# Value channels convolved on VectorE and all SiLUs on ScalarE in a gated delta stage

## The chip, the cores and the metric

The kernel runs on one core of a Trainium2 chip. Times are device microseconds (us) of one execution of the whole program; a profiled execution gives, beside its own time, a span from the first to the last instruction and a trace of every instruction of each engine. PE is TensorE's matmuls, PEld its weight loads, DVE is VectorE, ACT is ScalarE, POOL is GpSimd, SP is SyncE.

## The reference

The program is a chain of four blocks over x of shape (32, 256, 128). The first, a gated delta-rule attention with 16 heads of 64, is the one that changes:

```python
qkv = conv_general_dilated(cat(x@Wq, x@Wk, x@Wv).T, conv_w, padding=[(3, 0)], feature_group_count=3*KV)  # 4 taps
q, k, v = split(silu(qkv)); z = x @ Wz
q = l2norm(q) * 64**-0.5; k = l2norm(k)
def step(S, (qt, kt, vt, gt, bt)):
    S = S * exp(gt)
    S = S + k_t (v_t - k_t S) * b_t
    return S, q_t S
y = norm_w * rmsnorm(y) * silu(z);  out = y @ W_o
```

The rest (a top-1 expert layer, windowed attention, full attention with a top-2 expert layer) is the same before and after.

## The kernel before, in words

`delta_attention` works on 64 tiles of 128 rows: a tile holds 64 tokens of each of two sequences, and a sequence pair has four tiles in a row. The last three of every four carry a state S on from the tile ahead (`goes_on(t)`, line 741; "state tiles" below), the first of each four does not. The body of the hardware loop is eight tiles, unrolled, and each engine has its own program, written out by hand: the order in the source is the order of issue. PE fills PSUM banks that ACT and DVE empty; three rings (`NamedRing`, line 690) hold them: `proj` with 2 banks, `actb` with 4 (emptied by ACT), `dveb` with 2 (emptied by DVE). A fill waits until the bank's previous user is done, and `Uses` lists the order of users.

A tile's slot has two parts. In the **levels** a triangular 128x128 system per head is inverted in six steps: `join_a` (PE, line 1049) to a masked copy `yb` (DVE, line 1650), `join_t` (PE, 1061) to a copy into `T` (ACT, 1332), `join_tt` (PE, 1068) to a copy into `TT` (ACT, 1332); the last level is `join_last` (1079). Beside them run the solve steps r1 to r4 and o of the tile ahead (PE 1097 and 1087, DVE `correct`, 1599). In the **tail** come `query_squares` (962), the decay exponents (999, Exp on ACT 1290), for state tiles two products with the state, "ks" and "qs" (1142; DVE 1689 and 1699), the turned keys (979), the key-query products (1010; DVE `product`, 1577), the turned output (979, `turn_y`) and its projection (991).

The convolution is done in two ways. Queries are projected by channel (`query_chunks`, 952: eight f32 matmuls of 134 columns), and POOL applies their four taps on SBUF (`convolve`, 1401). Keys and values are projected per tap, with tap weights folded into `wc` (`taps`, 942): four f32 matmuls of 512 columns accumulate one bank, two banks for keys and two for values. The value taps stand between the level steps, some in halves of 256 columns. SiLU of keys, values and gates is a Tanh on ACT (`tanh_of`, 1248) and `(th + 1) * x` on DVE (`silu`, 1521); for queries Tanh on ACT (1261), DVE 1532, and a copy into `kqT` on ACT (1306, 1307).

The lines that matter most:

```python
def taps(b, src, ch, first, count, half=None):          # 935, PE
    mm = pe.matmul(bk[:, cols], src[:, j, :], w["wc"][:, j, ...])
def silu(b, ch, dst):                                   # 1515, DVE
    dve.scalar_tensor_tensor(dst, th[:, n % 2, :], 1.0, proj.banks[n % 2][:, :], ALU.add, ALU.mult)
```

Of the kernel before, what the change touches and what calls it, by code (L numbers as in the profile page):

```python
# [261 lines left out]
def delta_weights(ctx, nc, W_in, conv_w, wc):  # L262


    parts = 4
    n = 2 * KV // parts
# [4 lines left out]
    halved = ctx.enter_context(nc.semaphore("win_halved"))  # L271
# [8 lines left out]
    def sync_first(sp):  # L280
        for k in range(2):
            load(sp, k)

    def sync(sp):
        for k in range(2, parts):
            sp.wait_ge(used, TAPS * (k - 1))
            load(sp, k)

    def gpsimd(pool):
        half = 0  # L290
        for k in range(parts):
            pool.wait_ge(loaded[k % 2], 32 * (k // 2 + 1))
            if k * n >= KV:
                pool.tensor_scalar(win[:, k % 2, :], win[:, k % 2, :], 0.5, None, ALU.mult).then_inc(halved, 1)
                half += 1
                pool.wait_ge(halved, half)
# [5 lines left out]
    return sync_first, sync, gpsimd  # L302


# [369 lines left out]
class Uses:  # L674
# [7 lines left out]

    def at(self, t, name):
# [6 lines left out]
class NamedRing:  # L690
# [24 lines left out]

    def was_done(self, engine, b, t, name):
        engine.wait_ge(self.done.sem, self.done.at(b, self.uses.at(t, name)))
# [8 lines left out]
def delta_attention(nc, c, w, x_all, mr, gates, decay_rows, turns, sendings):  # L726
# [21 lines left out]

    def act_slot(t):
        names = ["x.0", "x.1"]  # L750
        for l in range(1, LEVELS - 1):
            names += [f"t.{l}.0", f"t.{l}.1"] + ["h"] * (l == 4) + [f"tt.{l}.0", f"tt.{l}.1"]
        return names + [f"tt.{LEVELS - 1}.0", f"tt.{LEVELS - 1}.1"] + ACT_D

    def dve_slot(t):
        names = ["a.0.0", "a.0.1"]
        for l in range(1, LEVELS):
            step = f"r{l}" if l < 5 else "o"
            names += [f"a.{l}.0", f"{step}.0", f"a.{l}.1", f"{step}.1"]
        state = goes_on(t)  # L760
        names += ["s.0", "s.1"] * state + ["sq"]
        return names + ["ks.0", "ks.1", "qs.0", "qs.1"] * state + DVE_D

    QP = [f"qp.{i}" for i in range(PAIRS // 2)]
    TAIL = ["y.0", "y.1"]
    ACT_D = ["ex.0", "ex.1", "k.0", "k.1"] + QP[0:2] + TAIL + QP[2:]
    DVE_D = [f"kq.{i}" for i in range(4)] + ["out"]
    KK = ["k0", "k1"]

    with ExitStack() as ctx:  # L770
# [3 lines left out]
        def signal(name, per):  # L774
# [8 lines left out]
        th = sb("th", [P, 2, 512])  # L783
        qp = sb("qp", [P, PAIRS, NB * (LEAD + BS)])
        qa = sb("qa", [P, PAIRS, P])
        qt = sb("qt", [P, PAIRS, P])

# [10 lines left out]
        kqT = sb("kqT", [P, PAIRS, 2, P])  # L798
        kqe = [sb(f"kqe{t}", [P, H0, 2, BS]) for t in range(TPB)]
        mTb = sb("mTb", [P, H0, P], BF16)  # L800
# [17 lines left out]
                         Uses(KK + KK + ["v0"], [["v1", "z0", "z1"] + KK + ["v0"]] * U, ["z0", "z1"]))  # L818
        actb = NamedRing(ctx, nc, "to_act", bank[2:6],
                         Uses(["h0"] + QP + ["h1"] + ACT_D, [act_slot(t) for t in range(U)], ["x.0", "x.1"] + TAIL))  # L820
        dveb = NamedRing(ctx, nc, "to_dve", bank[6:8],
                         Uses(["sq"] + DVE_D, [dve_slot(t) for t in range(U)],
# [5 lines left out]
        th_ready = signal("th_ready", proj.uses.per)  # L828
# [4 lines left out]
        qt_ready = signal("qt_ready", 2 * U)  # L833
        qs_ready = signal("qs_ready", 2 * U)
        q_ready = signal("q_ready", U)
        q_kept = signal("q_kept", U)
        sq_o = signal("sq_o", U)
# [60 lines left out]
        def _(sp):  # L898
# [14 lines left out]
            with sp.Fori(0, turns) as b:  # L913
                for t in range(U):
                    lone_wait(sp, actb.full.sem, actb.full.at(b, actb.uses.at(t - 1, "ex.1")), sp_passed)
# [10 lines left out]
        def _(pe):  # L926
# [8 lines left out]
            def taps(b, src, ch, first, count, half=None):  # L935


                cols = slice(0, 512) if half is None else slice(half * 256, half * 256 + 256)
                at = {"k": 0, "v": 2}[ch[0]] + int(ch[1])
                bk = proj.fill(pe, b, ch) if first == 0 else proj.banks[(proj.filled - 1) % 2]  # L940
                for j in range(first, first + count):
                    mm = pe.matmul(bk[:, cols], src[:, j, :], w["wc"][:, j, at * 512 + cols.start:at * 512 + cols.stop],  # L942
                                   start=(j == 0), stop=(j == TAPS - 1 and half != 0))
                if first + count == TAPS and half != 0:
                    mm.then_inc(proj.full.sem, 1)

            def query_chunks(b, i):

                bk = actb.fill(pe, b, f"qp.{i}")
                for two in range(2):  # L950
                    ch = 2 * i + two
                    mm = pe.matmul(bk[:, two * 256:two * 256 + NB * (LEAD + BS)], w["wq"][:, ch * P:(ch + 1) * P],
                                   hT[:, :, :].rearrange("p s n -> p (s n)"), start=True, stop=True)
                mm.then_inc(actb.full.sem, 1)

# [9 lines left out]
            def gate_tap(b, ch, half=None):  # L965
                at = int(ch[1])
                cols = slice(0, 512) if half is None else slice(half * 256, half * 256 + 256)
                bk = proj.banks[(proj.filled - 1) % 2] if half == 1 else proj.fill(pe, b, ch)
                mm = pe.matmul(bk[:, cols], hTz, w["wz"][:, at * 512 + cols.start:at * 512 + cols.stop], start=True,
                               stop=True)  # L970
                if half != 0:
                    mm.then_inc(proj.full.sem, 1)
# [29 lines left out]
            def products(b, hb):  # L1002

                banks = dveb.fill(pe, b, f"kq.{2 * hb}", banks=2)
# [2593 lines left out]
```

## Time and profile before

| | us |
|---|---|
| runs shown: median (lowest to highest) | 5835.81 (5833.74 to 5838.77) |
| the profiled execution: own time | 5841.28 |
| its span | 5838.3 |
| delta stage's 64 tiles, from decay to decay | 163.3 to 3339.4 |
| busy over the span: PE, PEld, DVE, ACT, POOL | 5122.9, 3860.2, 3577.0, 2858.5, 2679.6 |
| mean granted clock of TensorE | 0.936 |

The profile is of one execution. Busy times overlap between engines, and a merged row of the timeline (x8, x64) starts with its first instruction; the step to the next row of the same engine is what the group costs a busy engine, while its own length holds the end of the last instruction too. An f32 matmul shows as two records.

### The profile page before, as it was taken

What the parts mean: (1) busy time and instruction counts of PE and PEld (TensorE: products, weight loads), DVE (VectorE), ACT (ScalarE), POOL (GpSimd) and SP (SyncE); (2) the same over time, 40 slices, a digit from 0 to 9 for tenths busy, and PEclk for the clock granted to TensorE, in tenths of its full rate; (3) what the DMA queues carried; (4) which work ended last, traced back from release to release, by engine and by line L of the source; (5) the groups of instructions that cost most, each with busy time, mean ns of one, the idle gap of its engine ahead of it and who ended that gap; (6) DMA issues with size and microseconds to landing.
All of it is one profiled execution on the core that took longest, in us unless ns stands there. A gap on an engine that the chain in (4) does not pass through costs nothing. (4 is left out here: it accounts for less than half of the span.)

```text
span 5838.3 us, 206335 instructions
## 1 busy us (share of the span) xinstructions
PE 5122.9 (88%) x78381; PEld 3860.2 (66%) x78382; DVE 3577.0 (61%) x7018; ACT 2858.5 (49%) x5746; POOL 2679.6 (46%) x3029
## 2 busy tenths in 40 slices
PE   4899999999999999999999966779997899996696
PEld 3666666666776666666666755656665666665596
DVE  6666666666666666666666665454445666666544
ACT  1555555555555555555555511523333445443275
POOL 5666666666666666666666632410001100004653
PEclk9999999999999999999999977989999899996598
DMA  4000000000000000000000012210000000001124
GB/s 115 21 25 22 25 25 26 25 25 26 25 25 26 25 24 24 25 26 25 24 24 25 25 38 50 67 27 0 0 0 2 1 0 0 0 0 50 50 69 132
DMA packets 126316, 167.38 MB, mean 29 GB/s; under 512 B 33016, under 2 KB 110880, under 8 KB 123052
## 3 DMA queue, kind: packets, MB, share of 16 engines
q1 hardware_dynamic: 94924, 123.07, 7.1%
q0 software_dynamic: 14080, 26.64, 1.4%
q10 hardware_dynamic: 16640, 8.39, 0.7%
q8 instruction: 460, 7.54, 0.5%
q14 instruction: 212, 1.74, 0.1%
HBM read 118.84 MB, written 105.69 MB: 38 GB/s over the span
## 5 line engine op out<-in xcount | busy, mean ns | idle before, releaser
L942 PE MATMUL bank<-wc,shifted 128*128 128x512 f32 (+1 forms) x2344 | 1073.4, 579 | 11.5 <-issue 8.2
L942 PEld LDWEIGHTS bank<-wc,shifted 128*128 128x128 f32 x2344 | 411.2, 197 | 298.8 <-issue 285.9
L1332 ACT ACTIVATE TT<-bank 128x512 bf16<-128x512 f32 x640 | 367.7, 594 | 361.3 <-PE bank L1068 248.1
L1419 POOL TENSOR_TENSOR qa<-qa,qt 128x512 f32<-128x512 f32 x390 | 487.6, 1271 | 34.8 <-POOL qt L1414 34.8
L1097 PE MATMUL bank<-X,kqe 64*64 64x64 f32 x12480 | 447.2, 221 | 41.5 <-DVE rb L1604 19.5
L1414 POOL TENSOR_TENSOR qt<-qp,cq 128x256 f32<-128x256 f32 x780 | 459.4, 620 | 23.2 <-POOL qa L1419 23.2
L1097 PEld LDWEIGHTS bank<-X,kqe 64*64 64x64 f32 x12480 | 399.6, 134 | 87.9 <-issue 78.1
L1650 DVE TENSOR_TENSOR yb<-bank,masks 128x512 bf16<-128x512 f32 x512 | 352.0, 687 | 163.7 <-PE bank L1049 163.7
L1332 ACT ACTIVATE T<-bank 128x512 bf16<-128x512 f32 x512 | 287.2, 595 | 252.2 <-PE bank L1061 250.3
L3315 DVE TENSOR_REDUCE mxp_full<-bank_full 128x2 f32<-128x512 f32 x524 | 325.7, 685 | 112.6 <-PE bank_full L3064 112.6
L1806 POOL IOTA ids_l1m<- 128x128 int32 x1 | 0.2, 245 | 764.1 <-ACTq L146 764.1
L1049 PEld LDWEIGHTS bank<-T,mTb 128*128 128x128 bf16 x5120 | 202.6, 97 | 211.5 <-ACT T L1332 81.0
L1441 POOL TENSOR_TENSOR z<-z,o_rows 128x1024 f32<-128x1024 f32 x66 | 155.8, 2361 | 390.8 <-DVE z L1521 390.8
L1455 POOL TENSOR_SCALAR_AFFINE_SELECT kqe<-kqe 128x512 f32<-128x512 f32 x260 | 171.5, 660 | 328.0 <-DVE kqe L1577 298.8
L3233 ACT ACTIVATE pr_full<-bank_full 128x512 f32<-128x512 f32 x516 | 266.4, 603 | 97.5 <-PE bank_full L3093 97.5
L2826 POOL MEMSET ob<- 128x128 f32 x1 | 0.2, 204 | 656.3 <-POOLq L2939 656.3
L1049 PE MATMUL bank<-T,mTb 128*128 128x64 bf16 x5120 | 258.9, 194 | 48.0 <-ACT T L1332 48.0
L1604 DVE TENSOR_TENSOR rb<-v,bank 128x512 bf16<-128x512 f32 x260 | 178.3, 686 | 116.7 <-PE bank L1097 116.7
L1248 ACT ACTIVATE th<-bank 128x512 f32<-128x512 f32 x391 | 232.6, 595 | 25.1 <-PE bank L942 12.6
L3312 DVE TENSOR_REDUCE mxp_win<-bank_win 128x4 f32<-128x508 f32 x264 | 163.0, 682 | 110.3 <-PE bank_win L3055 110.3
L1414 POOL TENSOR_TENSOR qa<-qp,cq 128x256 f32<-128x256 f32 x260 | 153.6, 622 | 162.3 <-DVE TT L1592 158.7
L1592 DVE TENSOR_TENSOR TT<-mTb,mask 64x1024 bf16<-64x1024 bf16 x130 | 101.4, 780 | 204.3 <-ACT mTb L1297 202.3
(545 smaller groups left out, 12813.5 us busy)
## 6 DMA issues: line engine op xcount, KB each, us to landing
sent_l0f<-blank_l0f SPq DMA_DIRECT2D x64, 528.0 KB
sent_l1m<-blank_l1m SPq DMA_DIRECT2D x64, 528.0 KB
xin<-sent_l1m SPq DMA_DIRECT2D x139, 66.0 KB
taken_l1m<-back_l1m SPq DMA_DIRECT2D x16, 512.0 KB, 8.6
xin<-sent_l0f SPq DMA_DIRECT2D x75, 66.0 KB, 1.9
x_sb<-in_L_attn_x_dram SPq DMA_DIRECT2D x32, 128.0 KB, 2.8
cw_stage<-in_L_attn_conv_w_dram SPq DMA_DIRECT2D x4, 1024.0 KB, 6.2
x_rows<-x_sb ACTq DMA_DIRECT2D x8, 512.0 KB, 11.9
```

Source lines behind the costliest of these rows:

```text
L942: mm = pe.matmul(bk[:, cols], src[:, j, :], w["wc"][:, j, at * 512 + cols.start:at * 512 + cols.stop], start=(j == 0), stop=(j == TAPS - 1 ...
L1049: mm = pe.matmul(bk[:, i * HALF:(i + 1) * HALF], mTb[:, hh, :], left(T[:, hh, :], l), start=True, stop=True)
L1097: mm = pe.matmul(bk[of(s), i * D0:(i + 1) * D0], a[of(s), hh, :], X[of(s), hh, :], start=True, stop=True)
L1248: nc.scalar.activation(th[:, n % 2, :], proj.banks[n % 2][:, :], ACT.Tanh, scale=1.0 if ch[0] == "v" else 0.5).then_inc(th_ready.sem, 1)
L1332: nc.scalar.activation(dst, bk[:, :].rearrange("p (h a u) -> p h a u", h=8, u=1 << l), ACT.Copy).then_inc(actb.done.sem, 1)
L1414: ins = pool.tensor_tensor((qt if n else qa)[:, H, of(s)], qp[:, H, at:at + BS], tap, ALU.mult)
L1419: ins = pool.tensor_tensor(qa[:, H, :], qa[:, H, :], qt[:, H, :], ALU.add)
L1455: pool.affine_select(out=v, in_=v, compare_op=ALU.not_equal, fill=1.0, base=-s * BS, pattern=[[0, HALF_H], [-1, BS]], channel_multiplier=1 ...
L1604: ins = dve.tensor_tensor(rb[:, hs, :], v2[:, hs, :], bk, ALU.subtract)
L1650: dve.tensor_tensor(group(yb, G), bk[:, :].rearrange("p (a n) -> p a n", n=HALF), c["masks"][:, l, :].unsqueeze(1).to_broadcast([P, 8, HAL ...
L3233: nc.scalar.activation(pr[0:KEYS, u % 2, i, :], bk[0:KEYS, :], ACT.Exp, scale=SCALE).then_inc(st.done.sem, 1)
L3315: dve.tensor_reduce(mxp[:, 2 * first:2 * first + 2, at], bk[:, :].rearrange("p (s k) -> p s k", s=2), AX, ALU.max).then_inc(sc.done.sem, 1)
```

## The change

Values are no longer convolved on PE. Like queries, they are projected by channel (`value_chunks`: eight f32 matmuls of 134 columns with the plain weights `wv`); ACT copies the rows into `vp` and writes the last tap, scaled per channel, into `va` (`value_rows`: four copies and eight scaled copies of 128x128); DVE adds the other three taps (`value_taps`: 24 operations of 128x128 a tile, 12 for each half of the channels, scalar per channel); PE turns the eight 128x128 blocks back (`turn_v`), and ACT's SiLU takes them from the bank. All SiLUs become one ACT instruction each (function Silu in place of Tanh), so DVE's `silu` and `silu_q` and ACT's copies of queries go. Turned keys and queries (`kqT`) and the bf16 matrix `mTb` get two buffers. The solve steps of a tile ahead are packed: r1 and r2 at level 1, r3 at level 2, r4 and o at level 3; the state update at level 4; decay exponents and turned keys move from the tail into levels 4 and 5; `query_squares` moves from the head of the tail to its end. DVE's taps stand behind the last masks (first half) and among the last products (second half).

The diff, cut to what is spoken of below:

```diff
@@ tables @@
-    ACT_D = ["ex.0", "ex.1", "k.0", "k.1"] + QP[0:2] + TAIL + QP[2:]
-    DVE_D = [f"kq.{i}" for i in range(4)] + ["out"]
+    VP_AT = {2: VP[0:2], 3: VP[2:4]}
+    ACT_D = QP[0:2] + TAIL + QP[2:]
+    DVE_D = ["kq.2", "kq.3", "sq", "out"]
+    STEPS_AT = {1: "r1", 2: "r3", 3: "r4"}
@@ tensor, the loop @@
-                    taps(b, shifted[t % 2], "v0", 2, 2)
+                    gate_tap(b, "z0")
                     level_zero(b, t, 0)
                     level_zero(b, t, 1)
                     solve(b, t, "x", 0)
                     solve(b, t, "x", 1)
-                    taps(b, shifted[t % 2], "v1", 0, 2)
+                    gate_tap(b, "z1")
                     for l in range(1, LEVELS):
                         for G in range(2):
-                            if l == 2 and G == 1:
-                                taps(b, shifted[t % 2], "v1", 3, 1, 0)
                             join_a(b, t, l, G)
                             if l > 1:
                                 join_tt(b, t, l - 1, G)
...
+                            if l in STEPS_AT:
+                                solve(b, t, STEPS_AT[l], G)
+                        if l == 4 and goes_on(t):
+                            state(b, t)
                         if l == LEVELS - 1:
-                            actb.was_done(pe, b, t, "h")
-                            taps(b, shifted[t % 2], "k0", 0, 4)
-                            if goes_on(t):
-                                state(b, t)
+                            turn_k(b, t)
...
                         if l <= 2:
-                            taps(b, shifted[t % 2], "v1", l + 1, 1, 1)
+                            turn_v(b, t, l - 1)
+                        if l in VP_AT:
+                            value_chunks(b, 2 * l - 4)
+                            value_chunks(b, 2 * l - 3)
+                        for step in {1: ["r2"], 3: ["o"]}.get(l, []):
+                            solve(b, t, step, 0)
+                            solve(b, t, step, 1)
                         if l == 4:
+                            decay(b, t, 0)
+                            decay(b, t, 1)
                             turn_h(b, t + 2, "h")
-                            gate_tap(b, "z1", 1)
-                    query_squares(b, t + 1)
-                    decay(b, t, 0)
-                    decay(b, t, 1)
                     if goes_on(t):
                         from_state(b, t, 0, "ks")
-                        taps(b, shifted[t % 2], "k1", 0, 2)
-                        from_state(b, t, 1, "qs")
+                    actb.was_done(pe, b, t, "h")
+                    taps(b, shifted[t % 2], "k0", 0, 4)
                     decayed(b, t)
@@ scalar @@
+            def value_rows(b, i):
+                bk = actb.empty(act, b, f"vp.{i}")
+                own = bk[:, :].rearrange("p (a n) -> p a n", a=2)[:, :, 0:NB * (LEAD + BS)]
+                nc.scalar.activation(vp[:, 2 * i:2 * i + 2, :], own, ACT.Copy)
+                for two in range(2):
+                    ch = 2 * i + two
+                    ins = nc.scalar.activation(by_seq(va[:, ch, :]),
+                                               own[:, two, :].rearrange("p (s n) -> p s n", s=NB)[:, :, LEAD:],
+                                               ACT.Copy, scale=w["cv"][:, ch, LEAD:TAPS])
+                ins.then_inc(actb.done.sem, 1)
...
                         if l == 4:
-                            tanh_of(b, "z0")
+                            decays(b, t)
                             h_to_sbuf(b, t + 2, "h")
+                        if l == 5:
+                            squares_o(b, t)
+                            silu_q(b, t + 1)
+                            keys_turned(b, t)
@@ gpsimd @@
-            def convolve(b, f):
+            def convolve(b, f, beside=None):
...
+                    if n == 1 and beside:
+                        beside()
@@ vector @@
+            def value_taps(b, f, half, j):
+                for ch in range(4 * half, 4 * half + 4):
+                    n = V_TAPS * f + 4 * (TAPS - 1) * half + 4 * j + ch % 4
+                    if j:
+                        dve.wait_ge(va_taps.sem, va_taps.at(b, n - 3))
+                    own = by_seq(va[:, ch, :])
+                    tap = vp[:, ch, :].rearrange("p (s n) -> p s n", s=NB)[:, :, j:j + BS]
+                    dve.scalar_tensor_tensor(own, tap, w["cv"][:, ch, j:j + 1], own, ALU.mult, ALU.add
+                                             ).then_inc(va_taps.sem, 1)
...
+                        if l == 2:
+                            scale_k(b, t)
...
+                    sum_squares_o(b, t)
+                    actb.was_done(dve, b, t, VP[3])
+                    for j in range(TAPS - 1):
+                        value_taps(b, t + 1, 0, j)
+                    actb.was_full(dve, b, t, f"tt.{LEVELS - 2}.1")
+                    odd_columns()
                     decayed(b, t)
```

Three places show what the scheduling amounts to. First, ScalarE in levels 4 and 5 of a tile, before (T and TT are the solution and its transpose, th a Tanh, hT the next input tile):

```order
L1332 ACTIVATE T<-bank 128x32x16 [waits to_act_full]
...
L1248 ACTIVATE th<-bank 128x512 [waits proj_done,proj_full]
...
L1234 ACTIVATE hT<-shifted 128x2x3 [waits kept_ready,to_act_full]
L1235 ACTIVATE hT<-bank 128x2x64
...
L1237 ACTIVATE shifted<-hT 128x512 [waits hT_ready]
...
L1332 ACTIVATE TT<-bank 128x32x16 [waits to_act_full]
```

The same place after the change (ex is the exponential of the decays):

```order
L1352 ACTIVATE T<-bank 128x32x16 [waits to_act_full]
...
L1308 ACT_TABLE_LOAD
L1308 ACTIVATE ex<-bank 128x512 [waits to_dve_done]
...
L1308 ACTIVATE ex<-bank 128x512 [waits to_dve_done,to_act_full]
...
L1247 ACTIVATE hT<-shifted 128x2x3 [waits kept_ready]
L1248 ACTIVATE hT<-bank 128x2x64
...
L1250 ACTIVATE shifted<-hT 128x512 [waits hT_ready]
...
L1352 ACTIVATE TT<-bank 128x32x16 [waits to_act_full]
...
L1301 ACTIVATE sqT<-o_rows 128x1024 [waits ss_k]
...
L1281 ACT_TABLE_LOAD
L1281 ACTIVATE kqT<-kqT 128x4x128 [waits qa_ready]
```

Two table loads have come in, and the first stands with both exponentials and the next tile's rows ahead of the level-4 copies into TT. Second, VectorE in the tail of a state tile, before (X takes "ks", o_rows takes "qs", kqe the products):

```order
L1549 TENSOR_REDUCE ss<-sqT 128x16 [waits sq_o]
...
L1689 TENSOR_TENSOR X<-bank,gate_eg_all 128x8x64
...
L1692 TENSOR_TENSOR v<-v,X 128x1024 [waits to_dve_done]
...
L1699 TENSOR_TENSOR o_rows<-bank,gate_eg_all 128x8x64 [waits to_dve_full]
...
L1521 SCALAR_TENSOR_TENSOR k<-th,bank 128x512 [waits th_ready]
L1554 TENSOR_TENSOR z<-z,fs 128x1024 [waits f_ready,oz_ready]
...
L1577 TENSOR_TENSOR kqe<-bank,ex 128x4x128 [waits to_dve_full]
```

and after:

```order
L1722 TENSOR_TENSOR X<-bank,gate_eg_all 128x8x64
...
L1726 TENSOR_TENSOR v<-v,X 128x1024 [waits proj_done]
L1575 TENSOR_REDUCE ss<-sqT 128x16 [waits sq_o]
...
L1554 SCALAR_TENSOR_TENSOR va<-vp,cv,va 128x128 [waits to_act_done]
L1554 SCALAR_TENSOR_TENSOR va<-vp,cv,va 128x128 x3
...
L1554 SCALAR_TENSOR_TENSOR va<-vp,cv,va 128x128 [waits va_taps]
...
L1635 COPY T<-identb 128x1024 [waits to_act_full]
...
L1596 TENSOR_TENSOR kqe<-bank,ex 128x4x128 [waits to_dve_full]
...
L1606 TENSOR_TENSOR o_rows<-bank,gate_eg_all 128x8x64 [waits to_dve_full]
...
L1580 TENSOR_TENSOR z<-z,fs 128x1024 [waits f_ready,oz_ready]
```

The first two products now come ahead of "qs", and twelve taps and the copy of odd columns stand between "ks" and them. Third, PE in level 5 and the tail of a tile without a state, before:

```order
L942 MATMUL bank<-wc,shifted 128x512 [waits proj_done]
L942 MATMUL bank<-wc,shifted 128x512 x3
...
L1079 MATMUL bank<-TT,last 128x64 [waits to_act_done]
...
L962 MATMUL bank<-pick,sqT 128x16 [waits to_dve_done,sq_q]
...
L999 MATMUL bank<-rows_m,rows_w 128x512 [waits to_act_done,decay_rows_in1]
...
L979 MATMUL bank<-ident,k 128x128 [waits to_act_done]
...
L1010 MATMUL bank<-kqT 64x128 [waits to_dve_done]
```

and after:

```order
L1087 MATMUL bank<-identb,T 128x64 [waits to_act_done]
...
L992 MATMUL bank<-ident,k 128x128 [waits to_act_done]
...
L1098 MATMUL bank<-TT,last 128x64 [waits to_act_done]
L1098 MATMUL bank<-TT,last 128x64 x7
...
L944 MATMUL bank<-wc,shifted 128x512 [waits proj_done]
L944 MATMUL bank<-wc,shifted 128x512 x3
...
L1026 MATMUL bank<-kqT 64x128 [waits to_act_done,to_dve_done]
```

The 512-column matmuls that stood ahead of the last join now stand behind it.

## Rows read from the trace of the kernel before

**Rows 1.** The page's part 1; busy us by engine, 1000 to 1400 us; the decay line.

```profile
PE 5122.9 (88%) x78381; PEld 3860.2 (66%) x78382; DVE 3577.0 (61%) x7018; ACT 2858.5 (49%) x5746; POOL 2679.6 (46%) x3029
...
1000.00:1400.00 400.00, 378.62 (x6384) 276.35 (x6383) 265.84 (x398) 228.24 (x409) 255.29 (x284) 0.98 0.08 25
...
L999 PE MATMUL bank<-rows_m,rows_w x130: 375/377/634, 163.3 to 3339.4; 118*128 118x512 bf16 x130
```

**Rows 2.** PE's timeline over four tiles; columns: start us, length us, engine, line, operation.

```profile
1002.67 1.94 PE L962 MATMUL bank<-pick,sqT 128*128 128x16 f32 x16
...
1012.75 1.09 PE L979 MATMUL bank<-ident,z 128*128 128x128 f32 x8 [1.13 <-DVE z L1554]
...
1019.52 1.88 PE L942 MATMUL bank<-wc,shifted 128*128 128x512 f32 x4
...
1070.42 1.88 PE L942 MATMUL bank<-wc,shifted 128*128 128x512 f32 x4
...
1101.67 1.96 PE L962 MATMUL bank<-pick,sqT 128*128 128x16 f32 x16 [0.22 <-DVE S L1678]
...
1152.61 1.96 PE L962 MATMUL bank<-pick,sqT 128*128 128x16 f32 x16 [0.22 <-DVE S L1678]
...
1163.57 1.18 PE L952 MATMUL bank<-hT,wq 128*128 128x134 f32 x8
1164.59 1.04 PE L979 MATMUL bank<-ident,z 128*128 128x128 f32 x8
1165.55 1.10 PE L1010 MATMUL bank<-kqT 64*64 64x128 f32 x32
...
1171.10 1.88 PE L942 MATMUL bank<-wc,shifted 128*128 128x512 f32 x4
1172.82 0.64 PE L1037 MATMUL bank<-identb,mTb 128*128 128x64 bf16 x16
...
1179.88 0.68 PE L942 MATMUL bank<-wc,shifted 128*128 128x256 f32 x2
1180.39 0.40 PE L1049 MATMUL bank<-T,mTb 128*128 128x64 bf16 x8
...
1200.77 1.94 PE L962 MATMUL bank<-pick,sqT 128*128 128x16 f32 x16
```

**Rows 3.** ACT's timeline: a table load ahead of the stage, and level 4 of a tile.

```profile
101.54 1.28 ACT L498 ACT_TABLE_LOAD   x1
102.83 1.06 ACT L498 ACTIVATE gate_tmp<-gate_tmp 128x1024 f32<-128x1024 f32 x1
...
1043.32 0.21 ACT L1234 ACTIVATE hT<-shifted 128x6 f32<-128x6 f32 x1 [0.90 <-POOL x_sb L1494]
...
1044.26 1.07 ACT L1332 ACTIVATE TT<-bank 128x512 bf16<-128x512 f32 x2
```

**Rows 4.** DVE's timeline: small operations ahead of the stage, and the tail of a state tile.

```profile
88.46 1.14 DVE L526 TENSOR_SCALAR gate_h<-x_sb,mr 128x128 f32 x4 [0.37 <-issue]
...
1103.67 0.17 DVE L1538 COPY ss<-bank 128x16 f32<-128x16 f32 x1 [1.45 <-PE bank L962]
...
1104.89 1.21 DVE L1549 TENSOR_REDUCE ss<-sqT 128x16 f32<-128x1024 f32 x1
1106.02 1.28 DVE L1689 TENSOR_TENSOR X<-bank,gate_eg_all 128x512 f32<-128x512 f32 x2
1107.33 1.23 DVE L1692 TENSOR_TENSOR v<-v,X 128x1024 f32<-128x1024 f32 x1
```

**Rows 5.** Busy us and granted clock (0.50), 2 us at a state tile's "ks".

```profile
1054.00:1056.00 2.00, 2.00 (x30) 1.37 (x25) 2.00 (x4) 1.27 (x3) 1.73 (x1) 0.50 0.09 16
```

**Rows 6.** Timeline ahead of the loop: an operation of DVE beside one of POOL, and its usual length.

```profile
154.89 2.48 POOL L1419 TENSOR_TENSOR qa<-qa,qt 128x512 f32<-128x512 f32 x2 [0.18 <-POOL qt L1414]
...
156.85 1.08 DVE L1532 SCALAR_TENSOR_TENSOR qa<-qt,qa 128x512 f32<-128x512 f32 x1 [7.21 <-ACT qt L1261]
...
L1532 DVE SCALAR_TENSOR_TENSOR qa<-qt,qa 128x512 f32<-128x512 f32 x98 | 63.0, 685 | 0.0
```

More of the change, by code:

```diff
@@ L681, in __init__, with first @@
         self.all = ahead + [n for s in slots for n in s] + behind
+    def first(self, name):
+        return self.all[:self.ahead].index(name) + 1
     def at(self, t, name):
@@ L963, in query_squares, with gate_tap @@
                 mm.then_inc(dveb.full.sem, 1)
-            def gate_tap(b, ch, half=None):
+            def gate_tap(b, ch):
                 at = int(ch[1])
[L967 to L972, printed above, removed]
+                bk = proj.fill(pe, b, ch)
+                pe.matmul(bk[:, :], hTz, w["wz"][:, at * 512:(at + 1) * 512], start=True, stop=True
+                          ).then_inc(proj.full.sem, 1)
             def turn_heads(b, src, name):
@@ L1150, in _ @@
                 query_chunks(0, i)
+            for i in range(PAIRS // 2):
+                value_chunks(0, i)
             for ch in KK:
@@ new lines, in past_output @@
+            def past_output(b, t):
+                E = bass.ds(b * U + t, 1)
+                dve.wait_ge(oz_ready.sem, oz_ready.at(b, tail(t)))
+                dve.wait_ge(sq_o.sem, sq_o.at(b, tail(t)))
+                for half in range(2):
+                    hs = slice(half, None, 2)
+                    bk = dveb.empty(dve, b, f"qs.{half}")
+                    dve.tensor_tensor(o[:, hs, :], bk[:, :].rearrange("p (a n) -> p a n", n=D0),
+                                      gate("eg", E)[:, hs, :], ALU.mult).then_inc(dveb.done.sem, 1)
@@ L1627, in _ @@
             dve.wait_ge(zeroed, 2)
-            for ch in KK:
-                silu(0, ch, k2)
+            dve.wait_ge(actb.done.sem, actb.done.at(0, 1 + len(QP) + len(VP)))
+            for half in range(2):
+                for j in range(TAPS - 1):
+                    value_taps(0, 0, half, j)
             sum_squares_k(0, 0)
-            silu_q(0, 0)
-            squares_by_token(0, 0)
             scale_k(0, -1)
@@ new lines, in _ @@
+                        if l == 4:
+                            if goes_on(t):
+                                dve.wait_ge(S_ready.sem, S_ready.at(b, carried(t - 1)))
+                                for s in range(NB):
+                                    bk = dveb.empty(dve, b, f"s.{s}")
+                                    dve.tensor_tensor(S[:, s, :, :], S[:, s, :, :],
+                                                      bk[:, :].rearrange("p (k n) -> p k n", n=D0),
+                                                      ALU.add).then_inc(dveb.done.sem, 1)
```

407 lines of the change are left out of this document (188 added, 219 removed).

## Prediction

> **What bounds the kernel now.** I read the page's busy line first, then the busy times of one stretch of the delta stage, then PE's own timeline. Over the span PE is busy 88%; between 1000 and 1400 us it is 378.6 of 400 us, DVE 265.8, POOL 255.3, ACT 228.2 [rows 1]. Decay matmuls stand once a tile, and 64 tiles lie between the first at 163.3 and the last at 3339.4 us: 49.6 us each [rows 1]. So the stage takes 3176 of 5838 us and PE bounds it, but only by a little: it idles 5%, and each idle piece waits for a copy of ACT or DVE. An instruction taken from PE pays only until the ring through ACT and DVE becomes the longer way.
>
> The timeline gives the price of a tile by kind, between starts of query_squares (L962) and of the next tile's first value taps [rows 2]. Tail of a state tile: 1152.61 to 1171.10, 18.49 us; of a tile without, 1002.67 to 1019.52, 16.85. Levels: 1070.42 to 1101.67, 31.25 with a state update; 1171.10 to 1200.77, 29.67 without. So a state tile takes 49.74, one without 46.52, four of them (three and one) 48.94 on average. The remaining 0.68 of the 49.62 goes to the clock: in some state tiles TensorE has 1.2 GHz (0.50) behind query_squares and "ks", with PE busy throughout [rows 5]; the tile that starts at 1101.67 takes 50.94 to 1152.61, where 49.74 are to be had [rows 2].
>
> **The change, part by part.**
>
> *PE's work.* Two full value taps cost 1.72 us (1171.10 to 1172.82), and a tile has three such pairs; a half of 256 columns costs 0.51 (1179.88 to 1180.39), and there are four [rows 2]. Together 7.2. In their place come eight matmuls of 134 columns, 1.02 for four (1163.57 to 1164.59), and eight transposes, 0.96 (1164.59 to 1165.55) [rows 2]: 3.0. PE gains **4.2 us a tile**, 269 us over 64, if nothing else changes.
>
> *Wait at levels 4 and 5, new.* PE's last join needs the level-4 copies into TT. On ACT there now stand ahead of them, behind the last copy into T: a table load, 1.28 [rows 3]; two exponentials at 0.5 each, as a step of two copies (1.07 for two) shows; the next tile's rows, 0.94 (1043.32 to 1044.26) [rows 3]; then two copies, 1.07. That is 4.3, with two latencies 4.6. PE has ready for this time a join, two transposed joins, the turned keys and the last join itself, 2.2 by the steps of those groups. The four taps of a key bank, 3.5 us at the 1.72 a pair above, which covered this place, now come behind the last join. So PE waits **2.4 us** in every tile. The table loads: the one in rows 3 starts 0.01 behind the operation ahead of it and the next starts 0.01 behind its end, so I take 1.28. The Trainium skill (ScalarE: Activation LUTs, What ACT_TABLE_LOAD costs) puts about 1.38 us of drain on top of 1.28 at each change of set; by it the wait would be 3.8 and the stage 88 us longer. No drain shows in the trace. The second load stands ahead of the queries' SiLU and ends before PE has done the key taps.
>
> *Wait for VectorE ahead of "qs", new.* "qs" needs the two banks of the first products. DVE can start on "ks" only when PE has filled it, and then has in this order: X, 1.31 (1106.02 to 1107.33); v, and the sum of squares, 1.13 each (1104.89 to 1106.02) [rows 4]; twelve taps; odd columns, 0.63; two products, 1.3. A tap is an operation of 128x128 with a scalar per channel, which the trace does not have in this form. Nearest is gate_h, 128x128 with two such scalars: 1.14 for four, a step of 0.27 [rows 4]. Bounds: 0.17 (a copy of 16 elements [rows 4]) and 0.33 (the length of one gate_h alone, 1.14 less three steps of 0.27, were each to wait for the one ahead). At 0.27 the twelve cost 3.2 and DVE's list 8.8. PE meanwhile has four key taps, 16 products and four query matmuls, 5.7 us. It waits 3.1 in a state tile, where it waited 0.6 before: **+2.5**, and with PSUM latencies +2.7. With no "qs" in the other tiles their taps are covered, since DVE is idle behind the last masks; there PE's 1.13 wait for the gated output [rows 2] goes as well, because the sum of squares now comes ahead of the products.
>
> *Levels.* Value taps filled waits between level steps. Gate taps, turned values and value projections take most of those places, and packing r2 and o adds 0.5 of stall at levels 1 and 3. My placing of every group of PE, ACT and DVE by the steps in the rows puts a state tile at 50.6 (49.74 - 4.2 + 2.4 + 2.7, no change within the levels) and one without at 43.8 (46.52 - 4.2 + 2.4 - 1.1, and 0.2 stall). Average 48.9: **the gain is eaten up**.
>
> *Clock.* It fell behind stretches of many small matmuls. After the change such a stretch, with 2.4 us of idle time in it, runs from the state update to the key taps in every tile. I expect 1.2 GHz in most of them, over the key taps: 1.7 us lost in tiles without a state; in state tiles the wait for DVE absorbs it but for 0.5 at "ks". That is 0.8 a tile against 0.68 now: +0.1.
>
> *DVE beside POOL.* The scaling of keys, two SBUF operands of 1024 elements, moves from the tail into level 2, beside POOL's convolution. An operation with two SBUF operands took 1.08 us beside POOL and 0.685 on average [rows 6]. Taken at that ratio the scaling loses up to 0.7, and about half shows at the next join: +0.3 (bounds 0 and 0.7).
>
> *No cost.* POOL keeps its work; rsqrt moves into the convolution, which ends 22 us behind its start, where queries are wanted at 31: covered by 9 us, and 9 late it would stall products. DMAs: one 512 KB load more and 1.25 MB less ahead of the stage, where DVE is the last to finish. The first tile's taps, projections and table loads add some 4 us once.
>
> *Sum.* Per tile 48.9 + 0.8 + 0.3 = 50.0 against 49.6: +0.4, times 64 is +26, plus 4: **+30 us**. The profiled execution has 5841.3, which makes 5871; the median of the runs lies 5.5 lower, so I predict **5866 us**.
>
> **Rivals.**
>
> *The waits stay covered (faster).* If a tap takes 0.17 the twelve cost 2.0 instead of 3.2 (-0.9 a tile averaged), the clock stays up because PE's columns come in longer runs (-0.8), and POOL takes nothing from DVE (-0.3): 2.0 less per tile, 128 us, 5738. Half of that, the likelier outcome, is 5800. For it: PE's work is certain to fall by 4.2, my waits are placed by hand, and a lead of 1 us on ACT or DVE at one place would remove most of a wait. It decides when both new waits together stay below 4 us in a state tile. Against: before, the same engines already made PE wait 5% with much filler.
>
> *The clock falls a second time (much slower).* PE now idles 3.1 us at one piece ahead of "qs". If 1.2 GHz is granted behind it, the key taps there, 1.72, take twice as long, in state tiles: 1.7 x 48 = +82, 5948. The Trainium skill (TensorE: Matmul & The Clock Gate, HAM oscillation) says that waits between bursts let the gate close, so each burst starts cold. For it: the granted clock already falls in this stage. Against: in rows 5 it fell with PE busy, and rose again under 512-column taps.
>
> *Nothing moves.* The gain and the waits balance, as they do but for 0.4 in my sum.
>
> **How the numbers follow.** A measurement of this kernel tells about 0.2%, 12 us, from no change. My forecast, slower by 12 to 75 us: 0.35. Within 12: 0.15. The faster rival: 0.36. The clock rival, or a drain at each table load: 0.14. Both signs hold much, so the likeliest case's own range is 5850 to 5910. The range leaves out about a tenth on either side: 5745 (the faster rival at its full size) to 5955 (the clock rival). Faster 0.36, same 0.15, slower 0.49.
>
> **What would show it.** Right: PE's busy time in a 400 us stretch falls from 379 to about 340, with the tile period near 50; PE idle 2 to 3 us behind ACT's TT copies ahead of the last join, and about 3 ahead of "qs" with DVE's product as releaser; value taps of DVE at a step near 0.27; a table load of 1.28 twice a tile on ACT; the scaling of keys above 1.3 us. Wrong: a period below 48.5 with "qs" hardly waiting (the taps are cheap or start earlier); a clock of 1.00 throughout the levels and tail; or 0.50 over the taps behind "qs". The sum is wrong as a whole if idle time sits in levels 1 to 3 instead.

## The result, and the profile after

The changed kernel takes **5943.99 us** (median of three runs, 5934.96 to 5947.38) against 5835.81: 1.0182 times the time before, 95% interval 1.0159 to 1.0205. It is slower by 108 us. The forecast was slower by 30; the time lies inside the stated range, near its upper end, so the size of the loss needs an explanation that the forecast did not have. The profiled execution is the fastest of the three; its span of 5933.2 us is 94.9 above that of the kernel before.

The page's part 1 and the same stretch of 400 us as in [rows 1] (us busy by PE, weight loads, DVE, ACT, POOL, then granted clock):

```profile
PE 4910.6 (83%) x78517; PEld 3853.3 (65%) x78518; DVE 3709.2 (63%) x8058; ACT 3163.3 (53%) x6527; POOL 2745.1 (46%) x3019
...
1000.00:1400.00 400.00, 341.55 (x6278) 269.61 (x6281) 273.60 (x506) 261.25 (x499) 262.35 (x281) 0.97 0.08 25
```

PE's busy time falls from 378.6 to 341.6 us, as foreseen, and PE now idles 15% of the time, nearly three times as much as before. The granted clock falls by a hundredth here, and from 0.98 to 0.96 over 1000 to 2230 us. PE's timeline from the end of one state tile's levels to the next tile, with idle time and releaser in brackets:

```profile
1046.61 1.85 PE L978 MATMUL bank<-pick,sqT 128*128 128x16 f32 x16
...
1072.54 1.16 PE L1146 MATMUL bank<-X,kd 64*64 64x64 f32 x64 [0.65 <-DVE yb L1688]
...
1077.13 0.41 PE L1087 MATMUL bank<-identb,T 128*128 128x64 bf16 x8 [1.27 <-ACT ex L1308]
...
1078.54 0.66 PE L992 MATMUL bank<-ident,k 128*128 128x128 f32 x4 [0.27 <-ACT shifted L1250]
...
1079.86 1.16 PE L1158 MATMUL bank<-S,kqT 64*64 64x64 f32 x64
1080.95 3.70 PE L944 MATMUL bank<-wc,shifted 128*128 128x512 f32 x8
1084.58 1.10 PE L1026 MATMUL bank<-kqT 64*64 64x128 f32 x32
1085.61 1.18 PE L954 MATMUL bank<-hT,wq 128*128 128x134 f32 x8
1090.09 1.99 PE L1158 MATMUL bank<-S,kqT 64*64 64x64 f32 x64 [3.29 <-DVE kqe L1596]
1092.00 2.73 PE L944 MATMUL bank<-wc,shifted 128*128 128x512 f32 x4
...
1099.26 1.85 PE L978 MATMUL bank<-pick,sqT 128*128 128x16 f32 x16
```

Two waits are new: 1.27 us, released by ACT's exponentials, and 3.29 us ahead of "qs", released by DVE's product. Behind the second, "qs" takes 1.99 us where "ks" took 1.16, and two key taps (x4) 2.73 where the next two take 1.88: this is the clock. Two tiles on it fell behind the first wait too (columns: stretch, us, PE busy, granted clock, share of DMA engines, GB/s):

```profile
1178.63:1180.63 2.00, 1.56 (x27) 1.00 0.38 118
1180.63:1182.63 2.00, 1.07 (x12) 0.91 0.35 152
1182.63:1184.63 2.00, 1.92 (x21) 0.50 0.00 0
1184.63:1186.63 2.00, 2.00 (x70) 0.73 0.03 8
1186.63:1188.63 2.00, 2.00 (x6) 1.00 0.00 0
```

DVE in that tile, ahead of "qs", and ACT at levels 4 and 5, from the timeline:

```profile
1189.06 1.22 DVE L1575 TENSOR_REDUCE ss<-sqT 128x16 f32<-128x1024 f32 x1
1190.19 3.23 DVE L1554 SCALAR_TENSOR_TENSOR va<-vp,cv,va 128x128 f32<-128x128 f32 x12
1193.34 0.73 DVE L1635 COPY T<-identb 128x1024 bf16<-128x1024 bf16 x1
1193.96 1.28 DVE L1596 TENSOR_TENSOR kqe<-bank,ex 128x512 f32<-128x512 f32 x2
```

```profile
1179.53 1.28 ACT L1308 ACT_TABLE_LOAD   x1
1180.83 1.08 ACT L1308 ACTIVATE ex<-bank 128x512 f32<-128x512 f32 x2
...
1184.78 1.28 ACT L1281 ACT_TABLE_LOAD   x1
1186.07 1.15 ACT L1281 ACTIVATE kqT<-kqT 128x512 f32<-128x512 f32 x2
```

Summed over the 24 tiles between 1000 and 2230 us of each trace (us a tile; idle time is counted in pieces above 0.15 us; the clock is what is left of PE's busy time over that of the tiles in which no stretch was at 1.2 GHz):

| | before | after | change | forecast |
|---|---|---|---|---|
| period | 49.7 | 51.2 | +1.5 | +0.4 |
| PE's idle time | 2.5 | 7.0 | +4.6 | +4.5 |
| PE's work at full clock | 46.4 | 42.5 | -3.9 | -4.2 |
| lost to the clock | 0.8 | 1.7 | +0.9 | +0.1 |

1.5 times 64 tiles is 96 us, which is what the two spans differ by. The forecast's idle time is its waits (2.4, 2.7 in three tiles of four, -1.1 in the fourth) with 0.3 for the scaling of keys. The waits had been foreseen to 0.1 us in sum. The clock had not.

The changed kernel's trace has 27 stretches at 1.2 GHz in these 24 tiles, and each begins in a wait or just behind one: 15 at the 3.3 us ahead of "qs" (of 18 such waits), 12 at the 1.27 us at level 4 (of 24). The kernel before has 12, all of another kind: each begins at "ks", with PE idle 0.22 us in the 5 us ahead of it. PE there (stretch, us, PE busy, granted clock, share of DMA engines, GB/s):

```profile
1049.50:1051.50 2.00, 1.78 (x56) 1.00 0.00 0
1051.50:1053.50 2.00, 2.00 (x39) 1.00 0.00 0
1053.50:1055.50 2.00, 2.00 (x53) 0.51 0.09 16
```

So the 0.9 is a difference: the twelve that came with PE busy are gone, and 27 at waits have come.

### The profile page after: what moved, and what is told of

It is laid out like the page before. It is cut to its first block and busy times, and to the rows that moved or that the text cites. A ratio compares the mean times of both kernels' runs of the same rounds, so it can differ in the third digit from the quotient of the medians.

```text
span 5933.2 us, 208808 instructions
## 1 busy us (share of the span) xinstructions
PE 4910.6 (83%) x78517; PEld 3853.3 (65%) x78518; DVE 3709.2 (63%) x8058; ACT 3163.3 (53%) x6527; POOL 2745.1 (46%) x3019
## 5 line engine op out<-in xcount | busy, mean ns | idle before, releaser
L944 PE MATMUL bank<-wc,shifted 128*128 128x512 f32 x1056 | 545.8, 653 | 2.6 <-ACT shifted L1250 2.6
L1442 POOL TENSOR_TENSOR qt<-qp,cq 128x256 f32<-128x256 f32 x780 | 522.7, 701 | 11.8 <-POOL kqT L1447 11.8
L1447 POOL TENSOR_TENSOR kqT<-kqT,qt 128x512 f32<-128x512 f32 x390 | 488.7, 1274 | 34.8 <-POOL qt L1442 34.8
L1554 DVE SCALAR_TENSOR_TENSOR va<-vp,cv,va 128x128 f32<-128x128 f32 x1560 | 488.1, 383 | 0.5 <-ACT va L1272 0.4
L1485 POOL TENSOR_SCALAR_AFFINE_SELECT kqe<-kqe 128x512 f32<-128x512 f32 x260 | 197.2, 759 | 379.7 <-DVE kqe L1596 350.5
L944 PEld LDWEIGHTS bank<-wc,shifted 128*128 128x128 f32 x1056 | 205.1, 211 | 193.0 <-issue 181.3
L1321 ACT ACTIVATE mTb<-kqe 64x512 bf16<-64x512 f32 x260 | 163.3, 628 | 210.1 <-POOL kqe L1485 205.4
L1158 PE MATMUL bank<-S,kqT 64*64 64x64 f32 x6144 | 143.3, 258 | 156.2 <-DVE kqe L1596 156.2
L1087 PE MATMUL bank<-identb,T 128*128 128x64 bf16 x4096 | 205.1, 193 | 81.2 <-ACT ex L1308 81.2
L1238 ACT ACTIVATE X<-bank 128x512 f32<-128x512 f32 x262 | 142.3, 594 | 242.3 <-PE bank L992 151.2
```

The source lines that it names most:

```text
L944: mm = pe.matmul(bk[:, :], src[:, j, :], w["wc"][:, j, at * 512:(at + 1) * 512], start=(j == 0), stop=(j == TAPS - 1))
L1087: mm = pe.matmul(bk[:, i * HALF:(i + 1) * HALF], T[:, G * 8 + i, :], right(c["identb"][:, :], l), start=True, stop=True)
L1442: ins = pool.tensor_tensor((qt if n else qa)[:, H, of(s)], qp[:, H, at:at + BS], tap, ALU.mult)
L1447: ins = pool.tensor_tensor(qa[:, H, :], qa[:, H, :], qt[:, H, :], ALU.add)
L1485: pool.affine_select(out=v, in_=v, compare_op=ALU.not_equal, fill=1.0, base=-s * BS, pattern=[[0, HALF_H], [-1, BS]], channel_multiplier=1 ...
L1554: dve.scalar_tensor_tensor(own, tap, w["cv"][:, ch, j:j + 1], own, ALU.mult, ALU.add).then_inc(va_taps.sem, 1)
```

## Experiments

Theories: **A**, the loss is PE's wait for DVE ahead of "qs", its wait behind ACT's table load, and a clock that falls behind both; **B**, DVE, POOL and ACT as a whole bound the tile, so that work moved is paid elsewhere; **C**, the clock falls behind short matmuls whatever PE waits for, as the prediction had it. Ratios are to the kernel before on the same chip.

| kernel | us | ratio, 95% interval |
|---|---|---|
| changed | 5944.0 | 1.0182 (1.0159 to 1.0205) |
| e1_taps | 5835.3 | 0.9992 (0.9983 to 1.0002) |
| e2_decays | 5737.5 | 0.9820 (0.9802 to 0.9839) |
| e3_both | 5745.9 | 0.9842 (0.9826 to 0.9859) |
| e4_filled | 5860.6 | 1.0036 (1.0022 to 1.0050) |
| e5_no_load | 5831.4 | 0.9988 (0.9978 to 0.9998) |
| e6_thin_taps | 5804.3 | 0.9943 (0.9926 to 0.9961) |
| e7_before_half_v | 5771.6 | 0.9889 (0.9871 to 0.9907) |
| e8_ahead | 5656.3 | 0.9699 (0.9681 to 0.9716) |
| e9_filled_both | 5861.4 | 1.0040 (1.0025 to 1.0056) |
| e10_scale_k | 5917.9 | 1.0141 (1.0126 to 1.0157) |
| e11_all | 5657.3 | 0.9693 (0.9680 to 0.9706) |
| e12_spread | 5629.9 | 0.9637 (0.9621 to 0.9653) |

**The clock: e4_filled.** PE repeats matmuls where it waited.

```diff
-                query_chunks(b, 1)
+                query_chunks(b, 1, 7 if goes_on(t) else 1)
```

> The changed kernel, in which PE repeats the two matmuls of the second chunk of queries six times more in state tiles, into the same bank with the same values, where it otherwise waits 3.26 us for VectorE ahead of qs. No other work changes. Theory A (1.2 GHz is granted behind idle time): PE's wait is below 0.6, the granted clock stays 1.00 over qs and the taps behind it, which take 1.09 and 1.9 instead of 1.1 to 1.9 and 2.5 to 3.4; 48 x 1.2 = 58 less, about 5886 us (5870 to 5910). Theory C (the clock falls behind small matmuls, whatever PE waits for): 5935 to 5960, the same two prices.

PE's timeline in e4_filled, and its granted clock (the third number from the end) over "qs":

```profile
1169.12 3.92 PE L954 MATMUL bank<-hT,wq 128*128 128x134 f32 x32
1173.57 1.16 PE L1158 MATMUL bank<-S,kqT 64*64 64x64 f32 x64 [0.53 <-DVE kqe L1596]
1174.66 1.98 PE L944 MATMUL bank<-wc,shifted 128*128 128x512 f32 x4
```

```profile
1173.50:1175.50 2.00, 1.93 (x66) 1.54 (x67) 0.73 (x2) 1.17 (x2) 1.33 (x2) 1.00 0.00 0
```

More work on PE made the kernel 83 us faster: "qs" is at 1.16 again and the taps at 1.98. Only the clock can give that, since DVE's list, which releases "qs", is as long as it was: "qs" starts 10.20 us behind "ks" (1163.37) here and 10.23 in the rows above. Five stretches at 1.2 GHz are left in 24 tiles, of 27. For the changed kernel theory C falls; for the kernel before, whose clock fell with PE busy, it is not tested. The gain is more than the 58 expected, since "ks", at 1.5 to 1.9 us in 9 of 18 state tiles of the changed kernel, is there in 2 of 18 now, though the wait of 1.27 us ahead of it is as it was. Why the clock falls less often behind that wait once the other is filled, no run isolates.

**e9_filled_both** repeats level 5's second join as well.

> The changed kernel with both of its new waits filled on PE: the query matmuls repeated ahead of qs as in e4_filled, and the matmuls of level 5's second join repeated five times more (40 matmuls of 64 columns, some 1.2 us) where PE waits 1.27 us behind ScalarE's table load. The values are the same. Theory A (1.2 GHz is granted behind idle time, at either wait): no tile's taps or ks run at 1.2 GHz any more; e4_filled still had it in one tile in four, over the key taps (4.45 to 4.86 instead of 3.6) or ks (1.81); 5861 less 16 x 1.1 = about 5845 us, 5830 to 5858. Theory C (short matmuls make it fall): 5861 or more, since 64 x 40 short ones are added.

It is level with e4_filled, 16 us short of A's figure. Of the five stretches at 1.2 GHz in 24 tiles two are left, and no "ks", "qs" or key tap is in one, so the mechanism holds, and 40 short matmuls more a tile brought no fall of the clock. The two stand in tiles without a state, behind a wait of 1.9 to 2.2 us ahead of a gate tap (L984) for which the trace names no releaser. The added matmuls cost nothing where nothing else disturbs a tile: 51.4 us with a state and 43.8 without, in both kernels. Why the time does not follow by these 16 us stays open; three state tiles of the 24 take 51.7 to 52.2 us here, with the clock up.

**VectorE's list: e1_taps.**

```diff
-                    for j in range(TAPS - 1):
-                        value_taps(b, t + 1, 0, j)
...
                 product(b, t, 1)
+                value_taps(b, t + 1, 0, 0)
                 if goes_on(t):
                     past_output(b, t)
```

> The changed kernel, with VectorE's twelve first value taps taken from ahead of the first products: four behind the first two products, four behind the scaling of z, four behind the last products. Theory A (the time of the change is PE's wait for VectorE ahead of qs, its wait for ScalarE's table load ahead of the last join, and a clock that falls behind both waits): the wait ahead of qs falls from 3.26 to below 0.7 us in 48 of 64 tiles, and the taps behind it are at 1.9 us instead of 2.5 to 3.4; 5944 - 48 x 2.7 - 48 x 0.9 = about 5770 us, 5740 to 5810. Theory B (VectorE and GpSimd as a whole bound the tile now, so a tap moved is a tap paid elsewhere): the wait comes back ahead of the first masks or of the last products, 5920 to 5950. Theory C (the clock falls behind the small matmuls, whatever PE waits for): 5800 to 5820, the taps still at 2.5 to 3.4.

The wait ahead of "qs" is 0.37 and the taps behind it 1.98, as A says, and 109 us are gone. They are not 174: the clock still falls over "ks" (1.5 to 2.0 us in 14 of 18 state tiles) behind the 1.27 us wait, and DVE, with 16 taps behind its last products, makes PE wait 0.7 us ahead of the first level's masks (L1056, released by ss) in 21 of 24 tiles. So B has a part too.

**e6_thin_taps** shortens the taps in place, to 4 of 64 columns of each sequence, and so leaves most of the values' convolution out.

> The changed kernel in which each of VectorE's 24 value taps works on 4 columns of each sequence only instead of 64 (the values keep most of their first tap alone). All waits and the order stay. Theory A (the twelve taps ahead of the first products are PE's wait ahead of qs, and the other twelve cost nothing): the wait falls from 3.26 to about 1, by the 12 taps' shorter time, and the clock stays up behind it: 5944 - 48 x 2.2 - 83 = about 5755 us, 5720 to 5800. Rival (the taps cost elsewhere too, as VectorE's load or its port): below 5700.

```profile
1103.44 1.82 DVE L1555 SCALAR_TENSOR_TENSOR va<-vp,cv,va 128x8 f32<-128x8 f32 x12
```

Twelve of them take 1.8 us instead of 3.2: an instruction of one sixteenth of the columns keeps 0.15 of its 0.26 us. The wait falls to 1.8, not to 1, and the gain is 140 of the 189 expected. The clock stays up over "qs" and the taps behind it in 17 of 18 state tiles; at "ks" it falls in 9. The rival's figure, below 5700, is far off, so no hidden cost of the taps elsewhere shows.

**The table load: e5_no_load.** `ACT.Exp` becomes `ACT.Silu` in the decays, so the values are other ones.

> The changed kernel in which the decays go through SiLU in place of the exponential (the values are other ones), so that ScalarE stays with one table and loads none in the delta stage; everything else is as it was, in the same order. Theory A (the load of 1.28 us itself is PE's wait at level 4, and the clock falls behind that wait): the wait of 1.27 us goes in every tile, the clock stays up over ks: 64 x 1.3 + 48 x 0.7 = 117 less, about 5830 us, 5800 to 5860, with the wait ahead of qs still 3.2. Rival (the exponentials and the rows of h in that place are the cause, and the load only lies in their shadow): 5910 to 5945.

113 us less, where A had 117. ACT and PE in e5_no_load:

```profile
1094.79 1.09 ACT L1352 ACTIVATE T<-bank 128x512 bf16<-128x512 f32 x2 [1.55 <-PE bank L1080]
1095.76 1.09 ACT L1308 ACTIVATE ex<-bank 128x512 f32<-128x512 f32 x2
...
1096.42 0.41 PE L1087 MATMUL bank<-identb,T 128*128 128x64 bf16 x8
...
1099.15 1.16 PE L1158 MATMUL bank<-S,kqT 64*64 64x64 f32 x64
1100.24 3.70 PE L944 MATMUL bank<-wc,shifted 128*128 128x512 f32 x8
```

The wait of 1.27 is gone, and "ks" is at 1.16 in every state tile; behind the wait of 3.3 us ahead of "qs" the clock still falls, in all 18. Exponentials and rows of h stand where they stood, so the load was the whole wait. The edit takes out the second load of the tile too, and the time alone does not tell the two apart; the rows do.

**e2_decays** keeps the loads and moves them: the decays' matmuls behind "ks", their exponentials behind ACT's last columns, and the first keys' SiLU ahead of the queries' squares.

```diff
-            ... + (EX + ["h"]) * (l == 4) + [f"tt.{l}.0", f"tt.{l}.1"]
-        return names + KT + [f"tt.{LEVELS - 1}.0", f"tt.{LEVELS - 1}.1"] + ACT_D
+            ... + ["h"] * (l == 4) + [f"tt.{l}.0", f"tt.{l}.1"]
+        return names + KT + [f"tt.{LEVELS - 1}.0", f"tt.{LEVELS - 1}.1"] + EX + ACT_D
```

> The changed kernel, with ScalarE's table load and exponentials moved from level 4 to behind the last columns of TT (the decay matmuls behind ks), and the first keys' SiLU with its table load ahead of the queries' squares. Theory A: the wait of 1.27 us ahead of the transposed joins of level 4 and the 0.2 to 0.28 behind it go in every tile, and with them the fall of the clock behind them: 64 x 1.4 = 90, and 20 to 40 by the clock; about 5830 us, 5805 to 5865, with the wait ahead of qs as it is. Theory B: the time comes back as a longer wait ahead of qs, since VectorE starts there with ks and needs the exponentials for the products: 5910 to 5950.

```profile
1128.22 1.16 PE L1158 MATMUL bank<-S,kqT 64*64 64x64 f32 x64
1130.35 0.88 PE L1012 MATMUL bank<-rows_m,rows_w 118*128 118x512 bf16 x2 [0.97 <-ACT kqT L1238]
1131.06 3.60 PE L944 MATMUL bank<-wc,shifted 128*128 128x512 f32 x8
...
1138.41 1.16 PE L1158 MATMUL bank<-S,kqT 64*64 64x64 f32 x64 [1.61 <-DVE kqe L1596]
1139.51 1.98 PE L944 MATMUL bank<-wc,shifted 128*128 128x512 f32 x4
```

207 us less than the changed kernel, nearly twice what I expected, and 1.8% below the kernel before. Three things fell together: the wait at level 4; the decays' matmuls, 0.7 us, which left the levels for a place where PE waits; and every stretch at 1.2 GHz in state tiles, of which my expectation had 20 to 40 us. The stretch from "ks" to "qs" is as long as it was (10.19 us): half of its wait has turned into the decays and a new wait of 1 us for a bank ahead of them. In tiles without a state that wait is 2.06 us, and the clock falls behind it in five of six. The 1.61 us ahead of "qs" brought no fall in 18 tiles, so not every idle time does.

**e3_both** adds the edits of e1_taps.

> Both of these edits. Theory A: they add up, since each takes away a wait of its own: about 5660 us, 5620 to 5710, below the kernel before. Theory B: 5850 or more, with VectorE busy over 85% of the tail or its wait for exponentials as the new bound.

It did not add up: 5746, no better than e2_decays. The wait ahead of "qs" was down to 1.2 a tile on average already. Of it 0.9 went, and 0.8 came back as longer waits behind yb (0.34), ahead of the first level's masks (0.29) and of z (0.16). Here B is right.

**What PE's saving is worth: e7_before_half_v**, the kernel before with two of the values' four taps left out on PE.

> The kernel before, in which PE leaves out two of the four taps of the values (their convolution lacks its second and third tap), so 3.6 us of PE's work a tile of the 4.2 that the change takes away, and nothing is added for any other engine. Theory A (before, PE bounds the tile, and its saving is worth its full length until other waits come in its place): 5838 - 64 x 3.6 x (0.8 to 1) = 5610 to 5655 us. Theory B (the ring through VectorE and ScalarE is just behind, so that little of PE's saving would show even with no new work): 5720 to 5800, with PE's idle time grown by 2 us or more a tile.

```profile
1118.00 0.41 PE L1051 MATMUL bank<-T,mTb 128*128 128x64 bf16 x8 [0.46 <-ACT T L1334]
1123.59 0.41 PE L1051 MATMUL bank<-T,mTb 128*128 128x64 bf16 x8 [1.27 <-ACT T L1334]
...
1152.29 0.41 PE L1039 MATMUL bank<-identb,mTb 128*128 128x64 bf16 x8 [0.54 <-DVE x_sb L1563]
```

Only 63 of 230 us came: B. Of 3.6 us taken from PE in a tile, 1.1 shorten it (48.6 against 49.7) and 2.2 come back as idle time behind ACT's copies into T and DVE's tail. The value taps were filler. What the change puts in their place in the levels (turned values, value projections) is needed there as cover more than it costs.

**The scaling of keys: e10_scale_k** moves it from level 2 to level 3, ahead of the outputs' correction.

> The changed kernel with the scaling of keys (1.22 to 1.69 us on VectorE, beside GpSimd's convolution) moved from level 2 to level 3, behind the last two corrections of X, where VectorE waits 2.1 us for PE. If my term of the sum was right (0.3 us a tile shows at the next join, where PE waits 0.32 to 0.54 behind yb), that wait goes and 64 x 0.3 = 19 us with it: 5925 us, 5910 to 5935. If it cost nothing: 5938 to 5950.

26 us less by the medians (intervals 1.0126 to 1.0157 against 1.0159 to 1.0205), and the wait behind yb falls from 0.54 to 0.32 in state tiles. A state tile whose clock stays up takes 51.04 instead of 51.38, one without a state 43.8 in both: 0.25 a tile, which is 16 of the 26 us, and near my term of 0.3. The rest goes with the clock, which falls 19 times in 24 tiles instead of 27.

**A better order.** e8_ahead is e2_decays with the decay matmuls in the middle of the first key bank, eight of DVE's taps ahead of "ks" and four behind the first products. e11_all adds e10_scale_k's edit. e12_spread has four taps ahead of "ks", four behind the first products, four behind the scaling of z and twelve behind the last products.

> The kernel with the decays moved (e2_decays), and with the decay matmuls between the taps of the first keys instead of ahead of them, where PE waited 0.97 to 1.2 us for a bank; and of VectorE's twelve first value taps eight go behind the last masks, ahead of ks, where VectorE waits 2.3 to 5.5 us for PE, and four behind the first two products. Theory A: the waits ahead of qs (1.6) and of the decays (1.0 to 1.2) fall below 0.3 each and nothing else grows: 5737 - 48 x 1.4 - 64 x 0.9 = about 5610 us, 5590 to 5660. Rival (the decays land too late for VectorE's products, since ScalarE has them behind its last columns and a table load): the wait ahead of qs stays at 1 us or more, 5680 to 5740.

> The fastest kernel so far (e8_ahead) with the scaling of keys moved as in e10_scale_k. If the wait behind yb is a real one of the path: 5656 - 64 x 0.3 = about 5637 us, 5620 to 5650. If not: 5650 to 5665.

> The fastest kernel so far (e8_ahead) with only four of VectorE's value taps ahead of ks instead of eight, four behind the first two products, four behind the scaling of z and twelve behind the last products. In e8_ahead the eight taps ahead of ks took 4.7 to 5.6 us where they run beside GpSimd's products of z and of the decayed keys (128x1024 each), 2.1 us alone, and ks's reader started late in every second or third tile (48.0 us against 46.4). If that contention is what is left of the wait ahead of qs (1.96 us in those tiles), half of it goes: 5656 - 20 x 1.6 = about 5625 us, 5605 to 5645. If the taps behind the last products now delay the first masks instead: 5656 to 5690.

e8_ahead gave 5656 (5610 expected), e11_all the same (the wait behind yb fell, and nothing moved: it was no longer on the path). A reason for the first miss stands in the traces of e8_ahead and e12_spread, here the latter, DVE and POOL side by side:

```profile
1136.67 4.97 DVE L1555 SCALAR_TENSOR_TENSOR va<-vp,cv,va 128x128 f32<-128x128 f32 x4
1136.70 2.36 POOL L1472 TENSOR_TENSOR z<-z,o_rows 128x1024 f32<-128x1024 f32 x1
...
1139.02 1.95 POOL L1506 TENSOR_TENSOR kd<-k,gate_dec_all 128x1024 f32<-128x1024 f32 x1
```

Four taps, 1.1 us elsewhere, take 5.0 beside POOL's two products. With four there instead of eight, the wait ahead of "qs" is at most 0.9 us, where e8_ahead had 1.95 in every third state tile, and e12_spread takes **5629.9 us, 3.6% less than the kernel before** and 5.3% less than the change as it was made, with the same work.

## Why the prediction missed

- **PE's work**, -4.2: measured -3.9. The 0.3 is a remainder, which no run splits between what went and what came.
- **Wait at levels 4 and 5**, +2.4: measured 1.27 and 0.2 to 0.3 behind it, 1.5. The place was one group off. PE does not wait for the columns of TT, but already at level 4's second transposed join, for the bank that the exponentials have to empty (released by ex), and does its turned keys while the columns are copied. e5_no_load shows that the load is all of it.
- **Wait ahead of "qs"**, +2.7 for a wait of 3.1 that was 0.6: measured 3.26 in every state tile. The 0.6 holds for a third of them: the trace before has 0.24 ahead of the products in all 18 and 0.37 ahead of "qs" in six, so the change is +2.9. The tap's step of 0.27 was 0.26.
- **Other tiles**: 43.8 forecast, 43.81 measured where the clock stayed up (1204.60 to 1248.41).
- **Levels**, no change: PE's idle time within them grew by some 1.2 a tile (behind rb, yb and X), 0.3 of it foreseen as the scaling of keys. That made good for the 0.9 too much at level 5, so the sum of the waits was right to 0.1 partly by luck. The 0.2 to 0.3 that the sum adds for latencies had no row behind it either.
- **Clock**, +0.1: this is **the step that failed**. It measured +0.9 by the rows. By e4_filled 83 us hang on it in the changed kernel, 1.3 a tile. I took the fall as an effect of long runs of small matmuls, priced it once a tile over the key taps, and let the wait for DVE absorb it. In the changed kernel it is an effect of the idle time: it comes behind the 1.27 us wait in half of the tiles and at the 3.3 us wait in 15 of 18, where "qs" and two taps then stand on the path (1.7 us, nothing absorbs it). The rival with a second fall at "qs" had this mechanism; it got a part of 0.14, on the argument that in rows 5 the clock fell with PE busy. That its 5948 is the time to 4 us is in part luck: it put 1.4 a tile on the clock, for 0.9 by the rows, and PE's work made up 0.3. Why the clock fell in rows 5, before the change, no run here tells; that kind of fall is gone.
- The Trainium skill (TensorE: Matmul & The Clock Gate, A second HAM failure mode: psum-queue depth-cycling) says that short idle times between groups of matmuls, as PE goes round its PSUM banks, are enough to send the clock to and fro. The trace agrees, with idle times of 1.3 and 3.3 us, and e4_filled and e9_filled_both agree by taking them away; behind 1.6 us in e2_decays the clock stayed up.
- **Scaling of keys**, +0.3: held, at 0.25 by e10_scale_k. **Table load**, 1.28: held; the drain that the prediction quotes does not show, the operation behind starts 0.02 us after the load's end.
- **First tile**, +4: the first join of level 1 starts 4.4 us later (189.05 against 184.70).

On a deeper step the first paragraph of the prediction was too weak: it says that an instruction taken from PE pays only until the ring through ACT and DVE is the longer way, and then counts PE's saving in full within the levels. e7_before_half_v puts some 30% on it.

## What to carry to other kernels

Where an engine is 95% busy and the others some 60%, taking work from it can pay less than a third of its length, as here: find first which waits its work was covering. Price the clock by the idle time that a change makes ahead of long matmuls, and test it by filling the idle time with repeated matmuls, which cost no time of their own there. Work moved to another engine goes into a place where that engine waits; what stands ahead of the operation that the bottleneck waits for is paid in full, and a table load belongs behind the last operation of its engine that PE waits for.

## What the runs showed of the hardware

- TensorE at 1.2 GHz (0.50) for 3 to 4 us behind idle times of 1.27 us (12 of 24) and 3.3 us (15 of 18) in a busy stream; with the idle time filled, 5861 us instead of 5944 with more work on PE. Idle time is not the only way there: the kernel before fell to 0.50 twelve times with 0.22 us idle in the 5 us ahead.
- DVE's tap (two SBUF tensors, 128x128, a scalar by channel) has a step of 0.26 us. Beside POOL's products of 128x1024 one tap lasted up to 2.59 us in e12_spread and ended some 0.1 us behind POOL's operation:

```profile
L1555 DVE SCALAR_TENSOR_TENSOR va<-vp,cv,va x1560: 331/340/2590, 139.6 to 3149.4; 128x128 f32<-128x128 f32 x195
```

  Beside POOL's power of 128x16 it kept 0.26, and an operation that takes one of its tensors from PSUM kept its 0.68 beside POOL's convolution. The Trainium skill (VectorE: DVE Perf Modes, Two Vector instructions with no wait between them) names a second SBUF read interface, shared with GpSimd, for the second SBUF tensor of an operation; the trace agrees with that as the cause, which no run isolated.
- A tap of 8 columns costs 0.15 us against 0.26 for 128.
